# Decoder layer (token mixing, recurrence, 32 dense-evaluated experts): a three-part load of x, part of the mixing on GpSimd, and gated weight remainders

### What is the reference?

```python
# block 1
xs = pad(x, one step)[:, :-1]
k = (x*tmk + xs*(1-tmk)) @ Wk.T + bk            # v: tmv, Wv, bv likewise
r = silu(x*tmr + xs*(1-tmr)) @ Wr.T + br
t = max(u + k_t, w); e1 = exp(-w - t); e2 = exp(u + k_t - t)
a = e1*a + e2*v_t; b = e1*b + e2                # recurrence over steps
x = layernorm(x + ((a/b) * r) @ Wo.T + bo)
# block 2
x = layernorm(x + wkv(w2, u2, k=x, v=ctx))      # a second recurrence over steps
# block 3
probs = softmax(x @ router_w.T); rw, sel = top_k(probs, 8); rw = rw / sum(rw)
for e in range(32):
    w_e = rw where sel == e, else 0
    acc += (silu(x @ w_gate[e]) * (x @ w_up[e])) @ w_down[e] * w_e
x = layernorm(x + acc)
```

### What does the change do?

x comes in three parts (sequences 0-1, 2-3, 4-7) instead of two halves, with the first projection weights between parts 0 and 1 and the others ahead of part 2. DVE makes dx for parts 0 and 1 and POOL for part 2; DVE mixes r for part 2 after `times_r(0)`, and ACT's silu of r is in three parts, the third in front of its table load for exp and log. DVE builds `cen` and `halfI` after unit 0's mixing, PE projects k of unit 0 ahead of `center_x(0)`. In half 0 POOL's `rest_w(n + 2)` waits also for the up product of step n. DVE's `denominator2`, `value_ee`, `num2_newton(2)` and `rden2_error(3)` move from `late` to `early`, `norm1(3)` from `early` to `late`. PE transposes the gates after the gate product of step 1.

```diff
+X_PARTS = [(0, 2), (2, 4), (4, 8)]
...
 # sync
+            load_x(0)
             sp.dma_start(wp[:, K_, :, :], wproj[:, K_, :, :]).then_inc(s_wp[0], 16)
+            load_x(1)
             sp.dma_start(wp[:, K_ + 1:, :, :], wproj[:, K_ + 1:, :, :]).then_inc(s_wp[1], 16)
+            load_x(2)
...
 # gpsimd
+            def late_diff():
+                pool.wait_ge(s_x[2], 16 * CH)
+                pool.wait_ge(s["num1"], 1)
+                a, b = X_PARTS[2]
+                nc.gpsimd.tensor_tensor(dx[:, :, a:b, :], x[:, :, a:b, 1:PAD], x[:, :, a:b, 0:STEPS],
+                                        ALU.subtract).then_inc(s["late_dx"], 1)
...
                 for _ in range(3):
                     times(ew, ew, ew)
+                late_diff()
...
             for n in range(TILES):
                 if n > 0:
+                    pool.wait_ge(s["u"], n + 1)
                     rest_w(n + 2, n + 2)
...
 # scalar
+            def silu_r(i):
+                act.wait_ge(s["rmixed"], CH * (i + 1))
+                v_ = rmix[:, :, X_PARTS[i][0]:X_PARTS[i][1], :]
                 nc.scalar.activation(v_, v_, ACT.Silu).then_inc(s["silu_r"], 1)
...
             keep_wo()
             silu_r(1)
+            silu_r(2)
             exp_ln()
...
 # vector
+            def mix_r(i):
+                a, b = X_PARTS[i]
+                if i == 2:
+                    dve.wait_ge(s["late_dx"], 1)
...
+            diff(0)
+            mix_kv(0)
+            mix_r(0)
             dve.wait_ge(s_eye, 16)
             dve.wait_ge(s["cen"], 1)
             for k in range(CH):
                 nc.vector.tensor_scalar(cen[:, k, k * P:(k + 1) * P], ident[:, :], -0.5, 0.5 / DIM,
                                         ALU.mult, ALU.add).then_inc(s["cen"], 1)
-            nc.vector.tensor_scalar(halfI[:, :], ident[:, :], -0.5, None, ALU.mult).then_inc(s["cen"], 1)
-
-            diff(0)
-            mix(0, 0)
-            mix_r(0)
-            mix(0, 1)
             diff(1)
             mix_kv(1)
             mix_r(1)
+            nc.vector.tensor_scalar(halfI[:, :], ident[:, :], -0.5, None, ALU.mult).then_inc(s["cen"], 1)
             scans1(0)
             invert1(0)
             weigh1(0)
             times_r(0)
+            mix_r(2)
             scans1(1)
...
 # vector, early(n)
-                if n == 6:
-                    norm1(3)
                 if n == 8:
                     scan_q(2)
+                    denominator2(2)
                 if n == 9:
                     scan_q(3)
+                    denominator2(3)
                 if n == 10:
                     scan_p(2)
+                    value_ee(2)
                 if n == 11:
                     scan_p(3)
+                    value_ee(3)
                 if n == 12:
                     numerator2(2)
                     rden2_error(2)
+                    num2_newton(2)
                 if n == 13:
                     quotient2(2)
                     numerator2(3)
+                    rden2_error(3)
...
 # vector, late(n): the six lines above go, and
+                if n == 6:
+                    norm1(3)
...
 # tensor
             pe.wait_ge(s["consts"], 2)
-            center_x(0)
             pe.wait_ge(s_wp[0], 16)
             project_k(0)
+            center_x(0)
             project_v(0)
...
             up(1, 0, 0, 0)
-            turn_gates(0)
             pe.wait_ge(s["kept_v"], 2 * CH)
             up(0, 1, 1, 0)
+            turn_gates(0)
+            up(1, 1, 1, 0)
             near_gates(0)
             near_gates(1)
-            up(1, 1, 1, 0)
```

More of the change, by code:

```diff
@@ L149, in build @@
         var3_bank = [1, 6, 7]
-        s_x = [sem(f"x_in{i}") for i in range(2)]
+        s_x = [sem(f"x_in{i}") for i in range(len(X_PARTS))]
         s_ctx, s_vec, s_small, s_eye = sem("ctx_in"), sem("vec_in"), sem("small_in"), sem("eye_in")
         s_wp = [sem(f"wp{i}_in") for i in range(2)]
-        names = """consts pads small same cen ew ramp fall keepw wo_ps wo dx rmixed silu_r kvmixed k_proj v_proj r_proj
+        names = """consts pads small same cen ew ramp fall keepw wo_ps wo dx late_dx rmixed silu_r kvmixed k_proj v_proj r_proj
             kept_k kept_v kept_r relu_k e2 e1 e1z e2v num1 den1 rden1 wkv y1 o_proj kept_z x1 xs
@@ L181, in _, with load_x @@
         def _(sp):
-            hs = SEQS // 2
+            def load_x(i):
+                a, b = X_PARTS[i]
+                for c in range(CH):
+                    sp.dma_start(x[:, c, a:b, 1:PAD], xT[:, c, a:b, :]).then_inc(s_x[i], 16)
             sp.wait_ge(s["pads"], 1)
-            for c in range(CH):
-                sp.dma_start(x[:, c, 0:hs, 1:PAD], xT[:, c, 0:hs, :]).then_inc(s_x[0], 16)
+            load_x(0)
             sp.dma_start(wp[:, K_, :, :], wproj[:, K_, :, :]).then_inc(s_wp[0], 16)
+            load_x(1)
             sp.dma_start(wp[:, K_ + 1:, :, :], wproj[:, K_ + 1:, :, :]).then_inc(s_wp[1], 16)
-            for c in range(CH):
-                sp.dma_start(x[:, c, hs:SEQS, 1:PAD], xT[:, c, hs:SEQS, :]).then_inc(s_x[1], 16)
+            load_x(2)
             sp.dma_start(ctx[:, :, :, :], ctxT).then_inc(s_ctx, 16)
@@ L346, in _ @@
             act.wait_ge(s_eye, 16)
-            def silu_r(hf):
-                act.wait_ge(s["rmixed"], CH * (hf + 1))
-                v_ = rmix[:, :, hf * SEQS // 2:(hf + 1) * SEQS // 2, :]
+            def silu_r(i):
+                act.wait_ge(s["rmixed"], CH * (i + 1))
+                v_ = rmix[:, :, X_PARTS[i][0]:X_PARTS[i][1], :]
                 nc.scalar.activation(v_, v_, ACT.Silu).then_inc(s["silu_r"], 1)
@@ L637, in _, with diff @@
             line = lambda t_: t_[:, :, :].rearrange("p g s -> p (g s)")
[L639 to L642, removed]
+            def diff(i):
+                a, b = X_PARTS[i]
+                dve.wait_ge(s_x[i], 16 * CH)
+                nc.vector.tensor_tensor(dx[:, :, a:b, :], x[:, :, a:b, 1:PAD], x[:, :, a:b, 0:STEPS],
                                         ALU.subtract).then_inc(s["dx"], 1)
-                dve.wait_ge(s["dx"], hf + 1)
-            def mix_r(hf):
-                sl = slice(hf * hs, (hf + 1) * hs)
+                dve.wait_ge(s["dx"], i + 1)
+            def mix_r(i):
+                a, b = X_PARTS[i]
+                if i == 2:
+                    dve.wait_ge(s["late_dx"], 1)
                 for c in range(CH):
-                    nc.vector.scalar_tensor_tensor(rmix[:, c, sl, :], dx[:, c, sl, :], vec[:, TMR, c:c + 1],
-                                                   x[:, c, sl, 0:STEPS], ALU.mult,
+                    nc.vector.scalar_tensor_tensor(rmix[:, c, a:b, :], dx[:, c, a:b, :], vec[:, TMR, c:c + 1],
+                                                   x[:, c, a:b, 0:STEPS], ALU.mult,
                                                    ALU.add).then_inc(s["rmixed"], 1)
@@ L1062, in project_mixing @@
                 pe.wait_ge(s["wmix"], CH * (which - K_ + 1))
-                pe.wait_ge(s["dx"], 2)
+                pe.wait_ge(s["late_dx"], 1)
                 for mo in range(CH):
@@ L1097, in project_r @@
                     pe.wait_ge(s["y1"], CH * (u - 1))
-                pe.wait_ge(s["silu_r"], u // 2 + 1)
+                pe.wait_ge(s["silu_r"], min(u, 2) + 1)
                 seqs = slice(u * UNIT_SEQS, (u + 1) * UNIT_SEQS)
@@ L1128, in center_x @@
                     pe.wait_ge(s["near"], u - 1)
-                pe.wait_ge(s_x[u // 2], 16 * CH)
+                pe.wait_ge(s_x[min(u, 2)], 16 * CH)
                 seqs = slice(u * UNIT_SEQS, (u + 1) * UNIT_SEQS)
```

### What does the profiler show before the change?

How to read it: one execution, slowest core, us unless ns; L and a number is a source line. 1 busy time by engine, 2 the same in 40 slices (tenths; PEclk the granted TensorE clock), 3 DMA queues, 4 the chain that set the end, 5 groups by cost and what they waited for, 6 DMA issues and landing times.

```text
span 315.5 us, 3929 instructions
## 1 busy us (share of the span) xinstructions
PE 284.3 (90%) x1204; PEld 224.1 (71%) x1204; DVE 208.3 (66%) x332; ACT 196.6 (62%) x359; POOL 120.8 (38%) x104
## 2 busy tenths in 40 slices
PE   2998778979999987979999999999999999999980
PEld 1886567757888865757788878887776888888850
DVE  5798999989963648989738775466427644555423
ACT  1676656572636785752669557576868877777542
POOL 6852322220423466353332444344242444444200
PEclk9999799979999999999999999999999999999998
DMA  6900000014421131122311328533311424235002
GB/s 171 341 0 22 31 1 1 0 52 139 168 97 55 51 99 49 53 86 70 95 52 57 99 81 252 188 100 102 97 54 50 115 87 108 94 97 166 1 0 68
DMA packets 12833, 27.19 MB, mean 86 GB/s; under 512 B 1488, under 2 KB 4176, under 8 KB 12688
## 3 DMA queue, kind: packets, MB, share of 16 engines
q1 hardware_dynamic: 12288, 26.74, 27.3%
q10 hardware_dynamic: 528, 0.24, 0.3%
HBM read 25.80 MB, written 1.18 MB: 86 GB/s over the span
## 4 chain that ended last, share of the span: by engine, by line
PE 57%; DVE 20%; ACT 13%; issue 5%; DMA 3%; POOL 1%; SPq 1%; ACTq 0%; DVEq 0%; POOLq 0%
PE ps L1208 30%; PE ps L1220 16%; PE ps L1117 4%; DMA x<-in_xT 3%; DVE slot L699 2%; PE ps L1153 2%; ACT L485 2%; ACT L493 2%; ACT whi L481 2%; PE ps L1321 1%; DVE slot L793 1%; DVE slot L764 1%; ACT ps L485 1%; DVE ps L859 1%; DVE slot L727 1%
## 5 line engine op out<-in xcount | busy, mean ns | idle before, releaser
L276 POOL TENSOR_TENSOR wlo<-raw,whi 128x768 fp32r<-128x768 f32 x48 | 92.9, 1936 | 153.2 <-ACT whi L481 134.2
L1208 PE MATMUL ps<-x2h,whi 128*128 128x512 f32 x192 | 77.5, 405 | 0.1
L1208 PE MATMUL ps<-x2l,whi 128*128 128x512 f32 x192 | 76.4, 400 | 0.3 <-DVE x2l L756 0.3
L1208 PE MATMUL ps<-x2h,wlo 128*128 128x512 f32 x192 | 61.0, 398 | 1.8 <-POOL wlo L276 1.8
L859 DVE TENSOR_TENSOR ps<-ps,sg 128x512 f32<-128x512 f32 x48 | 33.4, 696 | 39.1 <-PE ps L1208 38.7
L865 DVE TENSOR_TENSOR hl<-ps,hh 128x512 fp32r<-128x512 f32 x48 | 33.0, 688 | 37.3 <-ACT hh L490 37.0
L490 ACT ACTIVATE hh<-ps 128x512 fp32r<-128x512 f32 x48 | 28.4, 593 | 46.1 <-DVE ps L859 46.1
L481 ACT ACTIVATE whi<-raw 128x768 fp32r<-128x768 f32 x48 | 40.4, 841 | 8.5 <-PE ps L1220 7.7
L1220 PE MATMUL ps<-hh,whi 128*128 128x512 f32 x96 | 39.6, 412 | 5.6 <-ACT hh L490 3.1
L1208 PEld LDWEIGHTS ps<-x2h,wlo 128*128 128x128 f32 x192 | 36.0, 189 | 11.8 <-POOL wlo L276 3.1
L1208 PEld LDWEIGHTS ps<-x2l,whi 128*128 128x128 f32 x192 | 36.3, 189 | 9.6 <-DVE x2l L756 0.7
(11 more groups left out here) (157 smaller groups left out, 375.3 us busy)
## 6 DMA issues: line engine op xcount, KB each, us to landing
raw<-in_experts SPq DMA_DIRECT2D x48, 384.0 KB, 3.0
gates<-gate_rows SPq DMA_DIRECT2D x14, 256.0 KB, 4.5
x<-in_xT SPq DMA_DIRECT2D x4, 256.0 KB, 6.0
ctx<-in_ctxT SPq DMA_DIRECT2D x1, 1024.0 KB, 9.7
wp<-in_wproj SPq DMA_DIRECT2D x1, 768.0 KB, 7.5
out<-dx SPq DMA_DIRECT2D x1, 512.0 KB, 4.1
out<-dx SPq DMA_DIRECT2D x2, 256.0 KB, 2.9
wp<-in_wproj SPq DMA_DIRECT2D x1, 256.0 KB, 6.0
```

The lines of the kernel that those rows point to most:

```text
L276: nc.gpsimd.tensor_tensor(wlo[i % SLOTS][:, :], raw[i % 2][:, :], whi[i % SLOTS][:, :].bitcast(f32), ALU.subtract).then_inc(s["w_lo"], 1)
L1208: last = mm(ps[:, 4 + 2 * i + which, :], part[w_][:, a:a + P], x_[:, k, hf * HT:(hf + 1) * HT], start=(m == 0), stop=(m == len(parts) - 1))
```

### How long did it take before?

| | before |
|---|---|
| median of 3 runs | 318.36 us (317.27 to 320.15) |
| profiled execution, its own time | 317.25 us |
| its span in the trace | 315.5 us, mean granted TensorE clock 0.985 |
| busy: PE, DVE, ACT, POOL | 284.3 (90%), 208.3 (66%), 196.6 (62%), 120.8 us (38%) |
| chain that ended last, by engine | PE 57%, DVE 20%, ACT 13%, issue 5%, DMA 3%, POOL 1% |

### What was expected?

DVE was taken to bound the start, and a chain of waits through ACT and DVE half 0 from 100 to 152 us; 0.5 (start) + 1.5 (norm) + 0.4 (transposes), about 2.4 us, gave 316.0 us, range 312.5 to 319.5.

### What happened to the run time?

Change in run time: +0.41%.

Over 39 runs of each kernel the changed one takes 319.77 us (median, 317.27 to 322.65), the one before 318.07 us (316.69 to 323.09). The ratio is 1.0041 with a 95% interval of 1.0024 to 1.0058: about 1.3 us slower, a small loss that is clear of the noise. The ratio leaves out executions in a slower state of the chip, the medians (1.7 us apart) do not. The profiled execution shows the same sign, a span of 317.8 us for 315.5.

What follows compares the result with a forecast made beforehand.

Steps and rivals of the forecast that it cites:

- moving a norm: Half 0, step 6: moving DVE's norm behind the hidden product removes PE's 1.07 us wait for hh; gain 1.5 us.
- the start: Kernel start: first scan about 3 us sooner, most lost again before the square behind ACT's third silu; 0.5 us kept.
- the gate transposes: PE transposing the gates behind a gate product: saves some 0.4 us.
- the other moves: DVE operations moved ahead of the hidden product: expose DVE's wait for hh but keep DVE's work; about 0.
- its way to a slower end: Exposed hh waits cost 0.6 us in each of six steps, 3.6 in all, start gives nothing: 320 us.
- The gate on POOL: Half 0, POOL's wait for the up product: does little where PE is ahead of DVE, the product having long ended.

### Why was the prediction wrong?

The forecast was 316.0 us, faster by 2.4, in a range of 312.5 to 319.5: 1.5 us from moving a norm, 0.5 from the start, 0.4 from the gate transposes, and nothing either way from the other moves. Measured was 319.77, slower by about 1.3.

**The main cause.** Six operations of DVE (the second block's denominators, weighted values, one Newton step and one error term) were moved from behind the hidden product (DVE's multiplication of the weighed gate by the up product) to ahead of it, in steps 8 to 13 of the first half. Behind that product ACT rounds the result to `hh`, and DVE then takes the remainder `hl`. The forecast said that this exposes DVE's wait for `hh` but keeps DVE's work, "about 0". That is the step that failed. It cost 6.3 us: in the traces these steps took 36.92 us instead of 30.62, with the six put back the changed kernel took 313.23 us instead of 319.77, and with the six moved alone the kernel before took 323.85 us instead of 317.63.

**Why about 0 was wrong.** In this stretch DVE sets the pace (in all of these steps but step 10, where ACT's table loads do), and the wait for `hh` of 0.66 us a step is DVE time. Nothing stands between the hidden product and `hl` any more to cover ACT's 0.60 us copy and the two handovers. The forecast named this as its way to a slower end, 0.6 us in each of six steps, but gave it no place in the sum; with POOL's subtractions cut to 16 columns the order alone was worth 3.54 us. That way ended at 320 us, within 0.3 us of the measured time, but by luck: its loss of 3.6 us is too small by 2.7, and so are its gains, by about as much. What it missed wholly is POOL. POOL's weight subtraction starts during the scan, and a DVE operation with both inputs in SBUF that comes up meanwhile is held until POOL ends: 2.08 us instead of 0.69. Before, the hidden product, with one input in PSUM, came next and ran unhindered (0.67 us) under POOL's subtraction, so that the held operation behind it lost less. After, the held operation came first and the hidden product waited behind it. So it goes in steps 8, 10 and 11. In steps 9 and 12 the kernel before lost less in another way: POOL had started 0.75 us ahead of the operation it held, so that this part of its subtraction passed under DVE's weighing. In step 13 the hold is the same in both, 2.31 us. The holds make the other 2.76 us: the difference of 6.30 us in steps 8 to 13 fell to 3.54 when POOL's subtraction was cut to 16 of 768 columns in both kernels. The lengths agree: over the six steps the held operations of the changed kernel ran 9.2 us longer than where POOL was cut short, those of the kernel before 6.5. The trace (2.08 us with two SBUF inputs, 0.67 with one) agrees with the Trainium skill, page "SBUF — State Buffer", section "Who interferes with whom": a DVE instruction with two SBUF inputs contends with a GpSimd instruction that reads SBUF, and one with at most one SBUF input, outside DVE's 2-port perf modes, does not.

**The norm.** Putting unit 3's first norm behind the hidden product of step 6 was forecast at 1.5 us; moved alone it gave 2.7 us (314.89 for 317.63). The mechanism was right, the size was not: the forecast counted the hold of one multiplication and a wait of PE, but the whole norm had stood between the weighing at 107.64 and the hidden product at 111.21, 3.57 us; without it the product comes 0.73 us behind the weighing, and step 8 comes 2.83 us sooner after step 6.

**The gate on POOL.** The forecast gave it little; without it the changed kernel took 320.11 us and the six steps 36.95. That was right.

**The start and the gate transposes.** They were forecast at 0.5 and 0.4 us. The loss of 6.3 and the gain of 2.8 leave 3.5 us, and 1.3 to 1.7 was measured, so about 2 us were gained by the rest of the change. No run isolated the start or the transposes, so what follows is read from traces alone, four of kernels with the new start and the moved transposes and four without.

The transposes wait for the router's probabilities from DVE, and PE now does another product of 1.40 us meanwhile. From the first gate product to the first down product it takes 16.05 us in two of the four and 16.73 in the other two, instead of 17.42: some 0.7 to 1.4 us, more than forecast. In the two with 16.73 the granted clock from 65 to 70 us is 0.69, and 1.00 in the other two.

For the start, the forecast had the first scan about 3 us sooner, and most of that lost again because the third silu and a table load stand ahead of the square. The first scan begins between 13.07 and 14.43 us instead of 15.88 to 16.40, and the square between 26.07 and 27.33 instead of 26.24 to 27.01: the gain is indeed gone there. The third silu waited for the late mixing in only two of the four traces (0.36 and 0.84 us); in all four it and the table load behind it (1.28 us) run ahead of the square. With the new start the first gate product began at 66.10, 65.30, 65.37 and 63.68 us, with the old one between 65.06 and 65.16: no clear gain, but more scatter.

### What carries over to other kernels?

Where an engine is the pacemaker of a loop that hands a tile to another engine and takes it back, something must stand between the two: moving independent work from that gap to the front costs the whole handover in each turn where that engine sets the pace (here 0.66 us in five of six steps), however equal the work is. Before moving work on DVE, lay POOL's timeline beside it: while POOL reads SBUF, let DVE do what has an input in PSUM, and keep operations with two SBUF inputs for later. A part of a change that is right (here the norm, 2.7 us) is best timed alone, for a loss elsewhere hides it.

### What did the runs show of the hardware that was not expected?

The hold works both ways. POOL's subtraction of 128 x 768 elements took 1.84 us alone, but 2.60 in step 8 of the changed kernel, where a DVE scan with two SBUF inputs was running when it came up: the scan (117.63 + 1.22 = 118.85) let POOL go, and then POOL held the denominator until 120.49. Even POOL's cut subtraction of 16 columns lasted 0.98 us where a scan was running, and ended with the scan. A DVE product with one input in PSUM and one in SBUF kept its 0.67 us in the middle of POOL's subtraction.

The latest of the new starts (66.10 us) goes along with a lower TensorE clock. In that trace of the changed kernel PE had waited 1.91 us for ACT at 28.20, and the window behind it shows (length, busy us and instructions of PE, weight loads, DVE, ACT and POOL, granted clock, DMA):

```profile
28.00:32.00 4.00, 3.80 (x11) 3.02 (x12) 1.86 (x4) 2.19 (x5) 1.37 (x1) 0.61 0.37 99
```

The granted clock is 0.61 over these 4 us, a mean of stretches at the two levels of 2.4 and 1.2 GHz, and 16 matmuls took 5.05 us that took 3.62 in the kernel before at full clock. The kernel before loses the clock too, later: 0.57 from 36 to 40 us, behind a PE wait of 2.23 us. In the execution with the six operations put back PE waited longer at this place, 2.38 us, and the clock stayed at 1.00; so what makes it fall here stays open.
